# Forward rows of a Fourier layer moved to other PSUM banks, and waits of TensorE left out

## The diff under test

The forward rows write banks 1, 6, 2, 7 instead of 2, 6, 3, 7, VectorE's `x_add` reads banks 1 and 2 accordingly, and the forward rows wait for three relus of the next pair (4n + 7) and no longer for the fourth. Beside it, waits of TensorE that another wait covers are left out: two ahead of the inverse columns, one each ahead of the forward rows, `grow` and the second weights. In the last layer the inverse columns keep the wait for the first pair's `v1_last`, and one for the second pair stands ahead of the loop.

```diff
             def cols_inv(n, first=False, last=False):
                 if last:
                     pe.wait_ge(v0_last, n - (L - 1) * BP + 1)
-                    pe.wait_ge(v1_last, n - (L - 1) * BP + 1)
-                    if not first:
-                        pe.wait_ge(r_ready, 4 * n)
+                    if first:
+                        pe.wait_ge(v1_last, n - (L - 1) * BP + 1)
+                    else:
                         pe.wait_ge(g_add, n)
                 else:
                     pe.wait_ge(v_ready, 2 * n + 2)
                     if not first:
-                        pe.wait_ge(r_ready, 4 * n)
                         pe.wait_ge(h_add, n)
-                        pe.wait_ge(g_add, n)
...
             def rows_fwd(n, final=False):
                 pe.wait_ge(ut_ready, 2 * n + 2)
-                pe.wait_ge(h_add, n + 1)
-                if not final:
-                    pe.wait_ge(r_ready, 4 * n + 8)
+                if final:
+                    pe.wait_ge(h_add, n + 1)
+                else:
+                    pe.wait_ge(r_ready, 4 * n + 7)
...
-                                a = mm(ps[64 * h:64 * h + 64, (2, 6, 3, 7)[g], 48 * kg:48 * kg + 48], ...
+                                a = mm(ps[64 * h:64 * h + 64, (1, 6, 2, 7)[g], 48 * kg:48 * kg + 48], ...
...
             def grow(n, relu_of=None):
                 pe.wait_ge(rt_ready, 2 * n + 2)
-                pe.wait_ge(g_add, n + 1)
-                if relu_of is not None:
+                if relu_of is None:
+                    pe.wait_ge(g_add, n + 1)
+                else:
                     pe.wait_ge(r_ready, 4 * relu_of + 1)
...
-            def modes_w2(n):
+            def modes_w2(n, final=False):
                 pe.wait_ge(x_ready, n + 1)
-                pe.wait_ge(h_add, n + 1)
+                if final:
+                    pe.wait_ge(h_add, n + 1)
...
             modes_w1(n + 2)
+            pe.wait_ge(v1_last, 2)
             cols_inv(n + 1, last=True)
...
             def x_add(n):
...
-                tt(XT[:]..., ps[:, 2:4, 0:144], X1[:]..., ALU.add).then_inc(x_ready, 1)
+                tt(XT[:]..., ps[:, 1:3, 0:144], X1[:]..., ALU.add).then_inc(x_ready, 1)
```

More of the change, by code:

```diff
@@ L492, in rows_fwd @@
                                 r = slice(32 * g, 32 * g + 32)
-                                a = mm(ps[64 * h:64 * h + 64, (2, 6, 3, 7)[g], 48 * kg:48 * kg + 48], UT[r, m:m + 2, :].rearrange("p a c -> p (a c)"),
+                                a = mm(ps[64 * h:64 * h + 64, (1, 6, 2, 7)[g], 48 * kg:48 * kg + 48], UT[r, m:m + 2, :].rearrange("p a c -> p (a c)"),
                                        K("row_fwd")[r, 48 * ri:48 * ri + 48], start=(ri == 0), stop=(ri == 1))
@@ L571, in _ @@
                 rows_fwd(n, final=True)
-                modes_w2(n)
+                modes_w2(n, final=True)
             l = L - 1
@@ L978, in x_add @@
                 ve.wait_ge(x1_ready, n + 1)
-                tt(XT[:].rearrange("p (i m) -> p i m", i=2), ps[:, 2:4, 0:144], X1[:].rearrange("p (i m) -> p i m", i=2), ALU.add).then_inc(x_ready, 1)
+                tt(XT[:].rearrange("p (i m) -> p i m", i=2), ps[:, 1:3, 0:144], X1[:].rearrange("p (i m) -> p i m", i=2), ALU.add).then_inc(x_ready, 1)
             def add_g(n, t):
```

## The program it belongs to

```python
def fourier_layer(x, fw_i):
    x_ft = jnp.fft.rfft2(x, s=(M, N), norm='ortho')
    lo = jnp.einsum('bixy,ioxy->boxy', x_ft[:, :, :M1, :M2], w_lo)    # 12 x 12 modes
    hi = jnp.einsum('bixy,ioxy->boxy', x_ft[:, :, -M1:, :M2], w_hi)
    out_ft = zeros.at[:, :, :M1, :M2].set(lo).at[:, :, -M1:, :M2].set(hi)
    return jnp.fft.irfft2(out_ft, s=(M, N), norm='ortho')

for i in range(4):
    x1 = fourier_layer(h, fw[i])
    x1 = jax.nn.relu(conv1x1(x1, w1_w[i], w1_b[i]))
    x1 = conv1x1(x1, w2_w[i], w2_b[i])
    h = h + x1
...
```

## The kernel as it stood

| what | value |
|---|---|
| time, median of three | 1265.12 us |
| the profiled execution: its own time, its span | 1261.31 us, 1259.4 us |
| busy: TensorE matmul (PE), weight load (PEld) | 1082.2 us (86%), 659.4 us (52%) |
| busy: VectorE (DVE), ScalarE (ACT), GpSimd (POOL) | 891.8 us (71%), 595.6 us (47%), 188.1 us (15%) |
| chain that ended last, by engine | PE 59%, ACT 15%, issue 10%, DVE 7%, POOL 4% |
| relus (L763, ACT) | 512 of 622 ns, 14% of that chain |
| stretch 90 to 345 us: PE busy, granted clock | 232.57 us, 0.99 |
| stretch 345 to 610 us: PE busy, granted clock | 243.15 us, 0.96 |
| stretch 610 to 880 us: PE busy, granted clock | 241.87 us, 0.99 |

### Profiler output for the unedited kernel

The page is one execution under the profiler, slowest core; times in us unless marked ns, Lnnn a source line. Parts: engine busy times, 40 slices in busy tenths (PEclk is TensorE's granted clock), DMA queues, the critical chain, the costliest instruction groups (busy, mean ns, idle before and its releaser), DMA issues.

```text
span 1259.4 us, 88023 instructions
## 1 busy us (share of the span) xinstructions
PE 1082.2 (86%) x40142; PEld 659.4 (52%) x40142; DVE 891.8 (71%) x1355; ACT 595.6 (47%) x1136; POOL 188.1 (15%) x227
## 2 busy tenths in 40 slices
PE   3879999999689999998689999997699996587895
PEld 2645555555555555554545555554556553254453
DVE  4748888888458888888278888887367775085498
ACT  2435555555245555554245555553477774023252
POOL 0010011111000111110001111110011118630000
PEclk9989999999989999999799999999899998797798
DMA  5000300000002000000003000000026100000001
GB/s 226 2 3 19 131 0 0 0 0 0 5 3 112 37 0 0 0 0 1 5 2 150 0 0 0 0 0 2 5 29 82 23 0 13 1 1 1 1 9 26
DMA packets 41734, 27.93 MB, mean 22 GB/s; under 512 B 39752, under 2 KB 40904, under 8 KB 41160
## 3 DMA queue, kind: packets, MB, share of 16 engines
q1 hardware_dynamic: 41672, 26.97, 7.3%
HBM read 25.92 MB, written 1.05 MB: 21 GB/s over the span
## 4 chain that ended last, share of the span: by engine, by line
PE 59%; ACT 15%; issue 10%; DVE 7%; POOL 4%; DVEq 0%; ACTq 0%; POOLq 0%
ACT R L763 14%; PE ps L466 10%; PE ps L445 9%; PE ps L493 9%; PE ps L477 9%; PE ps L518 4%; PE ps L537 4%; PE ps L505 3%; DVE RT L969 2%; PE ps L429 2%; PE ps L703 2%; PE ps L697 2%; PE ps L722 2%; POOL fws L1301 1%; POOL G L1306 1%
## 5 line engine op out<-in xcount | busy, mean ns | idle before, releaser
L763 ACT ACTIVATE R<-ps 128x512 f32<-128x512 f32 x512 | 271.3, 622 | 208.8 <-PE ps L466 183.4
L969 DVE STREAM_TRANSPOSE RT<-R 128x1024 f32<-128x1024 f32 x256 | 313.4, 1235 | 36.1 <-ACT R L763 22.6
L1257 POOL COPY Zs<-Z 128x288 f32 (+1 forms) x128 | 92.6, 724 | 780.3 <-PE ps L429 722.4
L974 DVE STREAM_TRANSPOSE UT<-ps 128x512 f32<-128x512 f32 x192 | 186.2, 1043 | 0.0
L429 PEld LDWEIGHTS ps<-w1c,Zs 64*32 64x32 f32 x12288 | 132.2, 107 | 99.4 <-issue 98.8
L429 PE MATMUL ps<-w1c,Zs 64*32 64x64 f32 x12288 | 154.3, 229 | 11.6 <-POOL Zs L1257 7.3
L505 PE MATMUL ps<-RT,qs 128*32 128x256 f32 x2048 | 139.7, 388 | 26.9 <-ACT R L763 9.9
L445 PE MATMUL ps<-cs,Zt 64*64 64x64 f32 x8192 | 153.6, 224 | 9.5 <-issue 5.7
L445 PEld LDWEIGHTS ps<-cs,Zt 64*64 64x64 f32 x8192 | 135.6, 137 | 44.8 <-issue 40.0
L466 PE MATMUL ps<-V,cs 25*64 25x512 f32 x2048 | 146.3, 620 | 5.9 <-ACT V L777 1.1
L757 ACT COPY V<-ps 128x512 f32<-128x512 f32 x192 | 105.2, 601 | 76.5 <-PE ps L445 76.5
(11 more groups left out here) (179 smaller groups left out, 918.3 us busy)
## 6 DMA issues: line engine op xcount, KB each, us to landing
fws<-in_fw SPq DMA_DIRECT2D x4, 4608.0 KB, 14.0
fws<-in_x SPq DMA_DIRECT2D x64, 64.0 KB
out<-fws SPq DMA_DIRECT2D x16, 64.0 KB, 2.1
cs<-in_const SPq DMA_DIRECT2D x1, 825.5 KB, 7.7
sm<-in_small SPq DMA_DIRECT2D x1, 435.0 KB, 5.2
fws<-in_ew SPq DMA_DIRECT2D x12, 16.0 KB, 2.1
R<-in_ew SPq DMA_DIRECT2D x1, 192.0 KB, 2.3
pbd<-in_pT SPq DMA_DIRECT2D x4, 0.4 KB
```

Of the source, the lines that this page charges most:

```text
L763: act.activation(r_part(g), ps[:, g, :].rearrange("p (w a x) -> p w a x", w=4, x=2), ACT.Relu).then_inc(r_ready, 1)
L969: ve.transpose(RT[:, i].rearrange("p a b c d -> p (a b c d)"), R[:, i].rearrange("p a b c -> p (a b c)")).then_inc(rt_ready, 1)
L974: ve.transpose(UT[:, :, 16 * j:16 * j + 16].rearrange("p m c -> p c m"), ps[:, 6 + j, :].rearrange("p (c x) -> p c x", x=32)).then_inc(ut_ ...
L1257: po.tensor_copy(Zs[:, :, :, 0:NKX], Z[:, :, :, bass.ds(t, 1), :].rearrange("p k x a i -> p k (a i) x")).then_inc(zs_ready, 1)
```

## Timing with the edit

The kernel now needs 2.6% less time.

The changed kernel takes 1235.09 us (median, 1230.78 to 1238.54) beside 1266.07 us for the kernel before on the same chip (1264.03 to 1267.37): a ratio of 0.9739, 95% interval 0.9698 to 0.978, so about 31 us less. The forecast was 1255 us with a range of 1247 to 1262. The profiled execution has a span of 1231.6 us in place of 1259.4. TensorE is busy for as long as before (1081.9 beside 1082.2 us), the mean granted clock is 0.947 beside 0.950, and the idle time between the stages of the loop is what went.

A forecast was written before the change was run, and what follows sets the result against it. Without the fourth relu, TensorE alone was to bound the loop of the first three layers. 0.10 us a turn, 9 us, plus 1 to 2 us for waits left out gave 1255 us, range 1247 to 1262.

The forecast's parts named there:

- what bounded the loop, and where the gain is cut off: Loop of layers 1 to 3: chain through four relus becomes one through TensorE alone; gain cut off at its 0.20 us gap.
- how much of TensorE's gaps closes: Ahead of the forward rows: of 0.20 us idle, 0.10 us a turn is won, 9 us; some hundredths stay.
- The row of the wait, 12.6 us in 66 places: Profile row the prediction cited: the forward rows' waits for relus over the whole run.
- the waits left out, put at 1 to 2 us: Waits left out ahead of grow and elsewhere: 1 to 2 us in all.
- the other waits save nothing: The other left-out waits stand where TensorE runs on without a gap.
- The feared slowdown: Denser TensorE gets clock 0.96 for 0.99 in two stretches: 14 us lost, more than 10 won, 1269 us; slower: chance 0.05.
- the second stretch: One of two stretches said to have clock 0.99, with 232.57 and 241.87 us of TensorE busy time.
- no new wait: VectorE and the second half of the relus keep slack, so no new wait is expected.
- the half microsecond of slack given to VectorE and the relus: VectorE and the second half of the relus keep about half a microsecond of slack.

## Review

### Why the prediction had the right direction and a third of the size

**The main cause.** TensorE's idle time shrank by 0.33 us in each of the 90 turns of the first three layers (7.60 to 7.27 us a turn), about 30 us of the 31 us measured, at two places. About 0.23 us of it went because the forward rows no longer wait for the fourth relu: with the banks and the relu wait alone the turn fell to 7.37 us and the kernel took 1242.82 us beside 1263.5. About 0.10 us went because one wait less stands in TensorE's queue ahead of grow, the stage behind the first weights: with this one wait left out as well, the turn was 7.28 us and the time 1237.68 us; with two more waits put there in the changed kernel, the turn was 7.46 us and the time 1249.2 us.

**Right: what bounded the loop, and where the gain is cut off.** The prediction said that four relus and five TensorE stages made a closed chain, and that without the fourth relu (0.55 us) only TensorE's idle time could be won. In the changed kernel the relus are out of the chain (1.3% of it between 90 and 860 us, 20.7% before) and TensorE runs its seven stages one after the other.

**Wrong, the step that failed: how much of TensorE's gaps closes.** The prediction took half of the 0.20 us ahead of the forward rows, 0.10 us a turn or 9 us, arguing that part of a gap stays at every change of stage, since 0.11 us stood ahead of grow although grow's semaphores had long come. But that 0.11 us was no fixed price of a new stage. It was the fourth instruction in TensorE's own queue: the queue has handed over the last of the first weights about 0.31 us before their matmuls end, and here each wait with a threshold computed in the loop adds an instruction of about 0.10 us. With three of them (the changed kernel), four (the kernel before) and five (two waits added to the changed kernel) the gap measured 0.01, 0.11 and 0.20 us. Ahead of the forward rows the queue works while grow's matmuls, 1.07 us, still run, so once the relu came early that gap closed wholly: 0.17 us of median idle time became a modelled overlap of 0.07 us, 0.24 us or 2.4 times the 0.10 us that was summed. The row of the wait, 12.6 us in 66 places, also counted low: it leaves out gaps such as the 0.14 us ahead of the forward rows at 647.82 us in the kernel before, and the overlap that a covered start gains.

**Wrong: the waits left out, put at 1 to 2 us.** On top of the new banks the one ahead of grow alone is worth 0.09 us a turn (7.37 to 7.28 us), 8 us in 90 turns; the medians of the times, 1242.82 and 1237.68 us, are only 5 us apart and their intervals overlap, so this size rests on the turn. The rows that the forecast was worked from list no queue instructions. The Trainium skill, page "Perfetto Trace Analysis", section "Identifying Dependency Chains", says that an instruction that waits on several engines may have EventSemaphore instructions put in ahead of it. The trace agrees: before the change, the forward rows' wait for h_add is such an instruction of its own (407.196 us). It shows register operations that carry waits too, as grow's for g_add (406.925 us), about 0.10 us each from start to start.

**The two halves don't add.** With the waits left out alone the kernel took 1262.34 us (ratio 0.9983, 0.9959 to 1.0008): grow started 0.10 us earlier, and the forward rows waited that much longer for the fourth relu (24.2 us of such waits in 92 places, in place of 12.6 us in 66). Ahead of grow a saving counts only once the relus have left the chain. That the other waits save nothing was forecast, and holds: their four are worth at most 0.01 us a turn.

**The feared slowdown did not come.** The forecast's way to 1269 us was a TensorE that runs denser and is granted a lower clock, 0.96 in place of 0.99. The mean granted clock of the run was 0.947 after and 0.950 before, and TensorE's busy time stayed within 0.3 us of the old. But for some of the first turns, the granted clock inside the loops of the first three layers was 1.00 (2.4 GHz) in both kernels: from 90 to 320, 360 to 595 and 630 to 875 us before, from 90 to 330, 365 to 580 and 625 to 850 us after. The 0.96 that the forecast read from the second stretch came from the borders between the layers, where the clock was 0.50 to 0.51 (1.2 GHz) from 343.8 to 357.5 and from 599.8 to 606.7 us, and not from a dense loop.

**Half right: no new wait.** None appears, but the half microsecond of slack given to VectorE and the relus was too much. In the changed kernel the last transpose for the forward rows ends at 406.52 us, the third relu at 406.63 us; the queue passes their semaphores at 406.56 and 406.67 us, and the forward rows start at 406.86 us. From the relu's instruction that is 0.19 us, of which 0.10 us is the instruction itself. At the inverse columns VectorE has no slack at all:

```profile
402.36 1.28 PE L475 MATMUL ps<-R,cs 64*32 64x512 f32 x16
402.63 0.90 DVE L992 TENSOR_TENSOR H<-H,ps 128x144 f32 x2 [0.50 <-PE ps L519]
...
403.63 1.12 PE L464 MATMUL ps<-V,cs 25*64 25x512 f32 x16
```

The inverse columns (L464) start 0.10 us after its addition to H (L992) ends (402.63 + 0.90 = 403.53 us), about one instruction of the queue later, and so they did before the change (403.83 + 0.87 = 404.70, then 404.80 us); 0.10 us is the median turn of both traces. The forward columns (L475), the stage before, end at the same time (403.64 us), so little is lost there now; what a later end of this addition would cost was not tried.

### What to carry to other kernels

When one wait is taken off a chain, add up what the next-longest chain leaves open, and count a gap as wholly won if the queue can do its waits while the stage before still runs. Where a tuned engine shows a small, constant gap between two stages though all semaphores have come, look at the queue's own instructions between them before calling it a fixed cost: here a single redundant wait with a computed threshold was 0.09 to 0.10 us a turn, because the stage before covered three instructions and not four. Four other redundant waits were together worth at most 0.01 us a turn. So drop first the waits that stand at such a gap. Moving them to a stage where the queue is far ahead should do as well, but was not tried here.

### What the runs showed of the hardware that was not expected

- A wait whose semaphore has long come is not free on TensorE where no running matmul covers it: an instruction of the queue, semaphore or register, takes 32 to 51 ns in its own record and about 0.10 us from start to start (406.828, 406.925, 407.025 us in the kernel before).
- The queue's head start over the matmuls differs by stage. Behind 96 matmuls of the first weights (1.17 us) it was 0.31 us; behind 16 of grow (1.07 us) it had passed the next semaphore 0.07 us after grow's first matmul (407.131 to 407.196 us), a head start of about 1 us.
- The releaser that a profile names for a short gap can be wrong: with two more queue instructions ahead of grow the profile blamed a relu for the 0.20 us, though the relu that grow waits for had ended 0.5 us before.
